# Attention and routed feed-forward on one core: the last units' output product in another PSUM bank, their values signalled alone, and sends moved between scatters

**Trace summary.** How to read it: one execution, slowest core, us unless ns; L and a number is a source line. 1 busy time by engine, 2 the same in 40 slices (tenths; PEclk the granted TensorE clock), 3 DMA queues, 4 the chain that set the end, 5 groups by cost and what they waited for, 6 DMA issues and landing times.

```text
span 360.0 us, 15376 instructions
## 1 busy us (share of the span) xinstructions
PE 313.5 (87%) x5630; PEld 236.6 (66%) x5630; DVE 288.0 (80%) x1031; ACT 241.1 (67%) x604; POOL 267.3 (74%) x349
## 2 busy tenths in 40 slices
PE   2969899999999999999998976777977999999950
PEld 1626766766775676676675654556866999999940
DVE  7786889879999999999999999877687666666620
ACT  3655799889889889888978965554433555555520
POOL 6584964475796898899899867787657777777771
PEclk9988999999999999999999999985999999999985
DMA  5345345324413423323211121262134433333110
GB/s 117 96 145 151 95 111 148 117 80 105 121 61 93 156 70 117 102 76 110 84 51 65 58 74 45 64 154 76 47 89 123 139 111 110 110 106 100 61 41 0
DMA packets 47158, 34.01 MB, mean 94 GB/s; under 512 B 9801, under 2 KB 42956, under 8 KB 47084
## 3 DMA queue, kind: packets, MB, share of 16 engines
q1 hardware_dynamic: 42440, 23.90, 23.8%
q0 software_dynamic: 4352, 9.00, 7.5%
q10 hardware_dynamic: 292, 0.13, 0.2%
HBM read 17.13 MB, written 10.04 MB: 75 GB/s over the span
## 4 chain that ended last, share of the span: by engine, by line
PE 62%; DVE 19%; issue 6%; ACT 6%; SPq 2%; POOL 1%; DMA 1%; POOLq 0%; DVEq 0%; ACTq 0%
PE m L1347 11%; PE sc L1255 9%; PE pv L1207 6%; PE sc L1132 6%; PE pv L1213 5%; PE m L1309 4%; DVE mx L987 4%; PE m L1302 4%; PE sc L1142 3%; PE sc L1125 3%; PE m L1225 2%; PE sc L1247 2%; PE m L1344 2%; DVE TV L993 2%; ACT PT L599 2%
## 5 line engine op out<-in xcount | busy, mean ns | idle before, releaser
L987 DVE TENSOR_REDUCE mx<-sc 128x8 f32<-128x512 f32 x128 | 82.2, 684 | 13.8 <-PE sc L1142 13.0
L474 POOL DMA_INDIRECT out<-fo,rr x71 | 70.0, 987 | 23.0 <-issue 19.7
L403 POOL DMA_INDIRECT records<-XR,pos x64 | 63.2, 988 | 19.1 <-issue 15.6
L599 ACT ACTIVATE PT<-sc 128x512 f32<-128x512 f32 x64 | 38.1, 595 | 20.6 <-issue 13.5
L1347 PE MATMUL m<-w,fgT 128*128 x284 | 50.7, 302 | 0.0
L1255 PE MATMUL sc<-fxT,w1s 128*128 128x128 f32 x284 | 45.5, 284 | 4.4 <-DVE w1s L975 3.7
L1058 DVE SCALAR_TENSOR_TENSOR fo<-m,rr 128x128 f32<-128x128 f32 x71 | 24.9, 350 | 29.5 <-PE m L1347 29.5
L1207 PE MATMUL pv<-PT,V 128*32 128x64 f32 x2048 | 43.0, 225 | 4.8 <-DVE XR L999 3.9
L378 POOL TENSOR_SCALAR xn<-XC,mv,rstd 128x128 f32<-128x128 f32 x56 | 44.2, 798 | 0.0
L581 ACT ACTIVATE fxT<-sc 128x128 f32<-128x128 f32 x71 | 19.7, 277 | 34.8 <-PE sc L1247 34.6
L1255 PEld LDWEIGHTS sc<-fxT,w1s 128*128 128x128 f32 x284 | 38.6, 197 | 6.4 <-ACT fxT L581 4.3
(11 more groups left out here) (208 smaller groups left out, 693.2 us busy)
## 6 DMA issues: line engine op xcount, KB each, us to landing
rr<-records SPq DMA_DIRECT2D x71, 72.0 KB, 1.9
XC<-in_x SPq DMA_DIRECT2D x16, 256.0 KB
C<-in_ctx SPq DMA_DIRECT2D x16, 256.0 KB, 3.8
Qd<-Qf SPq DMA_DIRECT2D x64, 64.0 KB, 1.9
Kd<-kb SPq DMA_DIRECT2D x64, 32.0 KB, 2.2
w<-in_L_ffn_W SPq DMA_DIRECT2D x16, 128.0 KB, 2.9
out<-fo,rr POOLq DMA_INDIRECT x71, 2.3
w1l<-in_L_ffn_W SPq DMA_DIRECT2D x8, 128.0 KB, 3.8
```

The lines of the kernel that those rows point to most:

```text
L403: nc.gpsimd.indirect_dma_start(out=records, out_offset=bass.IndirectOffsetOnAxis(ap=pos[:, u:u + 1], axis=0), in_=XR[:, u, :], in_offset=N ...
L474: nc.gpsimd.indirect_dma_start(out=out_rows, out_offset=bass.IndirectOffsetOnAxis(ap=rr[q][:, R_ID:R_ID + 1].bitcast(U32), axis=0), in_=fo ...
L599: nc.scalar.activation(pt[:, 0:2], sc[:, 0:2, 256:512], ACT.Exp)
L987: nc.vector.tensor_reduce(mx[c % 2][:, t:t + 2, HI * u:HI * u + HI], sc[:, t:t + 2, 0:256].rearrange("p t (i k) -> p t i k", i=HI), AX_X, ...
```

**Old kernel.**

| | before |
|---|---|
| time, median of 3 | 362.44 us (361.45 to 363.01) |
| the profiled execution | 361.68 us, span 360.0 us |
| PE busy | 313.5 us, 87% |
| DVE busy | 288.0 us, 80% |
| ACT busy | 241.1 us, 67% |
| POOL busy | 267.3 us, 74% |
| mean granted TensorE clock | 0.956 |

**Task.**

```python
x = x + tanh(g_xattn[0]) * xattn(layernorm(x), ctx, ctx, W_q, b_q, W_k, b_k, W_v, b_v, W_o, b_o)
# xattn: softmax(q k^T / sqrt(8)) v for each head, then @ W_o + b_o
x = x + tanh(g_ffn[0]) * ffn(layernorm(x), w_red, wg, W1, b1, W2, b2)
# ffn: gates = softmax(x @ w_red @ normalized(wg).T); idx = argmax(gates); score = max(gates)
#      (gelu(x @ W1[idx] + b1[idx]) @ W2[idx] + b2[idx]) * score
```

**Modification.** From slot 66 on (`APART`) the output product goes to `m1`, the bank of the keys, which are done by then, instead of the bank of the values. The values count up a semaphore of their own, and VectorE's transpose waits on that one. The residual comes behind VectorE's other operations on the slot's unit. On GpSimd the last gate norm comes before scatter 1, the sends of units 56 to 59 before scatter 3 and those of units 60 to 63 before scatter 9.

```diff
@@ -45,6 +45,7 @@
 T1 = (EARLY * P - NE * (P - 1)) // P
 T2 = NT - T1
 SLOTS = NU + LAGO
+APART = NU + 2
 
 
 def route_slots(g):
@@ -191,8 +192,8 @@
         md_ok = sem("md_ok")
         imask_ok, par_ok, bkp_ok = sem("imask_ok"), sem("par_ok"), sem("bkp_ok")
         s1_ps, mxa_ok, mx_ok, mT_ps, mS_ok, s2_ps, pt_ok = (sem(n) for n in ("s1_ps", "mxa_ok", "mx_ok", "mT_ps", "mS_ok", "s2_ps", "pt_ok"))
-        pv_ps, tv_ok, rec_ok, nv_ok, ot_ok, x1_ok = (
-            sem(n) for n in ("pv_ps", "tv_ok", "rec_ok", "nv_ok", "ot_ok", "x1_ok"))
+        pv_ps, val_ps, tv_ok, rec_ok, nv_ok, ot_ok, x1_ok = (
+            sem(n) for n in ("pv_ps", "val_ps", "tv_ok", "rec_ok", "nv_ok", "ot_ok", "x1_ok"))
         gsq_ok, gve_ok, g_pay, xw_ps, xwT_ok, xwt_ps, lgx_ok = (
             sem(n) for n in ("gsq_ok", "gve_ok", "g_pay", "xw_ps", "xwT_ok", "xwt_ps", "lgx_ok"))
         wt_ps, wt_ok, woc_ps, wox_ok, std_ok, peak_ok, lead_ok = (
@@ -211,6 +212,10 @@
 
             return k - LAGV + 1
 
+        def attn_out(k):
+
+            return m1[:, 0:DX] if k >= APART else pv[:, 2 * P:2 * P + DX]
+
         def block_of(t, b):
             return slice(32 * t, 32 * t + 32), slice(S * b, S * b + S)
 
@@ -222,7 +227,8 @@
             {route_slots(g)[i]: g for g in range(LAST)} for i in range(6))
         gate_done_at = {k + (g < LAST - 1): g for k, g in gate_at.items()}
         sends = {8: (0, 4), 9: (3, 1), 10: (3, 1), 11: (3, 1), 12: (3, 1), 13: (3, 1), 14: (3, 1), 15: (8, 0), 16: (4, 4),
-                 17: (4, 4), 18: (1, 7)}
+                 17: (4, 4), 18: (0, 4)}
+        late_sends = {3: (56, 60), 9: (60, 64)}
         last_count = m0[:, 2 * P:2 * P + (GROUPS[LAST][1] - GROUPS[LAST][0] + 1) * NE]
 
         def first_of_four(i):
@@ -449,7 +455,7 @@
                                         ALU.mult).then_inc(md_ok, 1)
 
             sent = 0
-            for s in range(NC + 4):
+            for s in range(NC + 3):
                 if 2 <= s < NC + 2:
                     spread(s - 2)
                 before, behind = sends.get(s, (0, 0))
@@ -468,8 +474,10 @@
 
             for i in range(NT):
                 q = i % NB
-                if i == 6:
-                    send(*GROUPS[LAST])
+                if i == 1:
+                    gate_norm(NC - 1)
+                if i in late_sends:
+                    send(*late_sends[i])
                 pool.wait_ge(f_out, i + 1)
                 nc.gpsimd.indirect_dma_start(
                     out=out_rows, out_offset=bass.IndirectOffsetOnAxis(ap=rr[q][:, R_ID:R_ID + 1].bitcast(U32), axis=0),
@@ -975,6 +983,15 @@
                 nc.vector.tensor_copy(w1s[i % 2][:, :], w1[:, bass.ds(e_of.pop(i), 1), :].rearrange("p o h -> p (o h)")
                                       ).then_inc(f_w, 1)
 
+            def residual(k):
+                n = k - LAGO
+                if 0 <= n < NU:
+                    dve.wait_ge(pv_ps, pv_turn(k))
+                    dve.wait_ge(xb_ok, n // CU + 1)
+                    dve.wait_ge(lgx_ok, n // CU + 1)
+                    nc.vector.scalar_tensor_tensor(out=XR[:, n, 0:DX], in0=attn_out(k), scalar=tg[:, 0:1], in1=XR[:, n, 0:DX],
+                                                   op0=ALU.mult, op1=ALU.add).then_inc(x1_ok, 1)
+
             for k in range(SLOTS):
                 s, j = k // CU, k % CU
                 n = k - LAG1
@@ -989,15 +1006,13 @@
                                                 AX_X, ALU.max).then_inc(done, 1)
                 n = k - LAGV
                 if 0 <= n < NU:
-                    dve.wait_ge(pv_ps, pv_turn(k))
+                    if k < APART:
+                        dve.wait_ge(pv_ps, pv_turn(k))
+                    else:
+                        dve.wait_ge(val_ps, k - APART + 1)
                     nc.vector.transpose(TV[:, :, :].rearrange("p a r -> p (a r)"), pv[:, 0:2 * P]).then_inc(tv_ok, 1)
-                n = k - LAGO
-                if 0 <= n < NU:
-                    dve.wait_ge(pv_ps, pv_turn(k))
-                    dve.wait_ge(xb_ok, n // CU + 1)
-                    dve.wait_ge(lgx_ok, n // CU + 1)
-                    nc.vector.scalar_tensor_tensor(out=XR[:, n, 0:DX], in0=pv[:, 2 * P:2 * P + DX], scalar=tg[:, 0:1], in1=XR[:, n, 0:DX],
-                                                   op0=ALU.mult, op1=ALU.add).then_inc(x1_ok, 1)
+                if k < APART:
+                    residual(k)
                 n = k - LAGV
                 if 0 <= n < NU:
                     dve.wait_ge(tv_ok, n + 1)
@@ -1014,6 +1029,8 @@
                 if 0 <= n < NU:
                     dve.wait_ge(nv_ok, n + 1)
                     nc.vector.transpose(OT[n % 2][:, :], NV[:, :, :, :].rearrange("p a l d -> p (a l d)")).then_inc(ot_ok, 1)
+                if k >= APART:
+                    residual(k)
                 if j == 1 and 2 <= s < NC + 2:
                     x_logits(s - 2)
                 if k == 1:
@@ -1189,8 +1206,8 @@
                 if k == LAGV:
                     pe.wait_ge(vden_ok, 3)
                     pe.wait_ge(wox_ok, 1)
-                if no >= 1:
-                    pe.wait_ge(x1_ok, min(no, NU))
+                if 1 <= no and k <= APART:
+                    pe.wait_ge(x1_ok, no)
                 last = None
                 if 0 <= n < NU:
                     c, u = n // CU, n % CU
@@ -1208,9 +1225,15 @@
                                     pv[32 * t:32 * t + 32, P * b:P * b + P].rearrange("p (h i q) -> p i h q", h=2, i=2)[:, i],
                                     vf[:, at:at + 32], PT[n % 2][:, HI * t + 2 * b + i, :].rearrange("p (h q) -> p h q", h=2),
                                     start=True, stop=True, skip_group_check=True)
+                if k >= APART and last is not None:
+                    last.then_inc(val_ps, 1)
+                if k == APART:
+                    pe.wait_ge(v_ok, NC)
+                if k > APART:
+                    pe.wait_ge(x1_ok, no)
                 if 0 <= no < NU:
                     pe.wait_ge(ot_ok, no + 1)
-                    last = nc.tensor.matmul(pv[:, 2 * P:2 * P + DX], OT[no % 2][:, :], wox[:, :], start=True, stop=True,
+                    last = nc.tensor.matmul(attn_out(k), OT[no % 2][:, :], wox[:, :], start=True, stop=True,
                                             skip_group_check=True)
                 if last is not None:
                     last.then_inc(pv_ps, 1)
@@ -1337,6 +1360,8 @@
             def f_back(k):
                 p = k % 2
                 e = e_of.pop(k)
+                if k == 1:
+                    pe.wait_ge(x1_ok, NU)
                 pe.wait_ge(f_gT, k + 1)
                 if k >= 2:
                     pe.wait_ge(f_out, k - 1)
```

**After the run.** Change in run time: +0.93%.

The changed kernel takes 366.09 us (median of 14 executions, 363.48 to 369.34), the kernel before, in the same sitting, 362.78 us (360.01 to 367.22). The ratio is 1.0093, with a 95% interval of 1.0059 to 1.0127: slower by 3.4 us. Ratios in this document are estimated from the runs of the faster of two states alone and are not quotients of the medians.

The account below looks back on a forecast made before the run. The prediction took GpSimd's scatter sequence after the first feed-forward result to set the end: 6.4 us moved work - 3.0 idle spells - 1.4 earlier result = +2.0 us, or 364.4 us, range 361.2 to 366.4.

Parts of the forecast that it names:

- GpSimd's issuing of scatters bounds the end: Feed-forward end on GpSimd: 71 output scatters issue one behind the other, 0.98 us each with 0.30 us between them.
- 6.4 us of work move behind the first scatter, and GpSimd's idle spells there take up 3.0 of it: GpSimd behind the first scatter: four sends (5.0 us) and gate norm (1.4) arrive; idle spells of 0.43, 0.56, 2.02 fill.
- Work taken from ahead of the first scatter buys only waiting: GpSimd ahead of the first scatter: its sequence ended just when the first result came, so shortening it only lengthens the wait.
- The first feed-forward result comes 1.4 us earlier, since VectorE's transpose no longer waits for the output product: Attention's last slots: two transpose waits of 0.67 and 0.74 us shorten, taking 1.4 us off the first result's time.
- The other side, a result 5 us earlier by a higher clock of TensorE: Attention loop: busier TensorE clocks up earlier, first result 5 us sooner, idle spells filled; net -1.6 us, about 360.8 us.

**Why the prediction was right, but for one term.**

The main cause: four sends and a gate norm came to stand behind the first output scatter, in a sequence of GpSimd that sets the end of the kernel. From the first scatter's start to the last one's end it took 99.35 us before and takes 102.63 after the change, 3.28 us more, and the kernel ends 7.7 us after the last scatter (7.8 before). The kernel got slower by 3.4 us (ratio 1.0093, interval 1.0059 to 1.0127). Forecast were 2.0 us more, 364.4 us with a range of 361.2 to 366.4; the 366.09 measured lie near its upper edge.

- *GpSimd's issuing of scatters bounds the end.* Right. The scatters run one behind the other, 0.98 us each with 0.30 between, until after TensorE has finished (in the changed kernel its last products start at 350.80 us and the last scatter at 358.12). Three operations of 3.11 us in all whose results nothing used, added to the kernel before behind all sends, made it slower by a ratio of 1.0079 (1.0039 to 1.012).
- *6.4 us of work move behind the first scatter, and GpSimd's idle spells there take up 3.0 of it.* Right in mechanism and size: 3.4 us were to be left, and the stretch grew by 3.28 us. The 3.0 came out by luck, though: 0.43 of it is a spell ahead of the first scatter, which work behind it can't fill, and two spells behind it, of 0.09 and 0.26 us above the usual 0.30, were left out. The spells behind it come to 2.93 us, and the moved work to 6.3 us. With GpSimd's part of the change made alone that stretch was 102.73 us, and the kernel was slower by a ratio of 1.0057 (1.0014 to 1.01). With the four sends of units 56 to 59 put back ahead of the first scatter, behind the gate norm that VectorE waits for, and the changed attention kept, the loss was gone (0.9988, interval 0.9951 to 1.0026). With four more sends moved behind the first scatter than the change moves, the ratio was 1.0267 (1.0211 to 1.0323).
- *Work taken from ahead of the first scatter buys only waiting.* Right: GpSimd then stood idle for 6.81 us until the first result was there.
- *The first feed-forward result comes 1.4 us earlier, since VectorE's transpose no longer waits for the output product.* This is the step that failed. From the transpose of slot 66, the first that the change touches, to the first result it took 31.25 us before and 31.48 after. Two other kernels with the attention of before (GpSimd's part of the change alone; three operations added on GpSimd) took 32.00 and 32.24 us, and two more with the changed attention (with no send, or with eight, of units before 60 behind the first scatter) 31.52 and 31.67. The averages are 31.83 and 31.56 us. With one trace of each kernel it stays open whether there is no gain or one of a few tenths; in no pair of these traces is it 1.4. Of two waits of 0.67 and 0.74 us, one went and the other became one of 0.90 us on the values themselves: TensorE's values took 1.08 us there, at the granted clock of 0.50 in that stretch (1.2 GHz), and not the 0.65 us of slots at the full clock (1.00, 2.4 GHz). The wait of 0.74 us had not been the product's alone in the first place: the values took 1.08 us there too, and only about 0.45 us of it came from the product. The residual, for whose new place the prediction set no cost, had stood between the transpose and the operation that needs its result. There it started inside the transpose's own 0.45 us. Behind the other operations it makes a slot of VectorE 1.56 us instead of 1.44, which is 1.1 us over nine slots, an estimate. How far these costs reach the first result, and not only VectorE, was not tested by itself. With the gain of 1.4 us at nothing the sum is 362.78 + 3.4 = 366.2 us; 366.09 was measured.
- *The other side, a result 5 us earlier by a higher clock of TensorE,* did not come about. In the 5 us from 235 on, in which the remaining wait starts, the changed kernel was granted 0.50, and in none of these traces did the first result come 5 us earlier. The low clock is no mark of the new order: with GpSimd's part of the change alone, 0.50 was granted from 230 to 235 us and from 240 to 245.

The Trainium skill, "Advanced Engine Details and Errata", section "The Read-Write Bubble", says that on VectorE the latency of the memories shows as a bubble between instructions. The trace agrees where one operation needs the result of the one ahead: the reciprocal behind the transpose starts 0.47 us after the transpose's start, 0.03 after its end. The residual, which doesn't need that result, started 0.37 us after the transpose's start in the kernel before, 0.08 ahead of its end, so that part of the time was hidden there.

The attention's part made alone, with one send left ahead of the gate norm of units 56 to 59, was slower too (1.0044, interval 1.0003 to 1.0084); in its trace VectorE waited 1.92 us for that norm. In the changed kernel the norm stands ahead of that send and ended 1.2 us before VectorE read it, so that this loss isn't part of its 3.4 us, though the two parts' ratios (1.0057 and 1.0044) happen to add up to about 1.0093. In that one trace GpSimd was late because it waited 2.11 us for an operation of ScalarE (0.41 before, 0.76 in the changed kernel), which came behind TensorE at a granted clock of 0.50. Whether the other executions were slower for the same reason is left open.

**What to carry to other kernels.**

Before work is moved on an engine, see where that engine waits: what counts of its sequence is what stands behind the last point at which it waits for somebody else. In this kernel, work moved from ahead of such a point to behind it was paid in full, except for what fitted into idle spells there, and the work that was taken away became a longer wait. In such a sequence also look for the one short operation that another engine needs, and keep it ahead of long issues: in two kernels that differ only in whether four sends stand ahead of a gate norm or behind it, the ratio was 1.0125 or 0.9988.

**What the runs showed of the hardware that was not expected.**

An operation that doesn't depend on the one ahead of it was partly free on VectorE where it stood between two of which one needs the other's result: the residual of 0.32 us added 0.24 us behind the second transpose, and 0.14 us between the first transpose and the reciprocal, 0.61 us from transpose to reciprocal with it and 0.47 without.

An issue of an indirect transfer of 128 rows mostly held GpSimd 0.96 to 0.98 us, about as much as a power over 128x4 elements (1.04 us); the other operation of the gate norm, also over 128x4 elements, took 0.24 us. So here one small operation on this engine cost as much as the issue of a whole transfer, and another a quarter of it.
